# The D x term as a diagonal matmul in TensorE's sum, and the first norm's statistics from two accumulating ScalarE passes

**Profiler page.** The page is one execution under the profiler, slowest core; times in us unless marked ns, Lnnn a source line. Parts: engine busy times, 40 slices in busy tenths (PEclk is TensorE's granted clock), DMA queues, the critical chain, the costliest instruction groups (busy, mean ns, idle before and its releaser), DMA issues. The chain is left out here.

```text
span 4509.6 us, 36981 instructions
## 1 busy us (share of the span) xinstructions
PE 3828.4 (85%) x8720; PEld 1617.5 (36%) x8720; DVE 4190.0 (93%) x3437; ACT 3109.1 (69%) x6741; POOL 3576.7 (79%) x2651
## 2 busy tenths in 40 slices
PE   5678998989889898988979889798988979899766
PEld 2233433434333343433434333343433334343322
DVE  2599999999999999999999999999999999999994
ACT  3676767677686776768677676766767677676652
POOL 1487887878888888888878888888888888788793
PEclk7898999989999899999989999999999989899889
DMA  2302012130211213012121301213021121301200
GB/s 70 113 26 106 28 36 101 43 106 28 99 40 42 99 38 106 30 51 90 38 104 35 111 24 40 99 40 106 32 75 63 43 98 38 108 28 34 87 14 14
DMA packets 126153, 279.89 MB, mean 62 GB/s; under 512 B 23392, under 2 KB 23392, under 8 KB 125936
## 3 DMA queue, kind: packets, MB, share of 16 engines
q1 hardware_dynamic: 125936, 277.54, 18.5%
HBM read 242.85 MB, written 34.64 MB: 62 GB/s over the span
## 5 line engine op out<-in xcount | busy, mean ns | idle before, releaser
L501 POOL TENSOR_TENSOR bx<-u,b_all 128x1024 f32<-128x1024 f32 x1024 | 2411.0, 2358 | 633.7 <-DVE hs L1126 607.2
L1126 DVE TENSOR_TENSOR_SCAN hs<-hs,bx 128x1024 f32<-128x1024 f32 x1024 | 2343.8, 2289 | 63.1 <-ACT hs L667 48.1
L857 PE MATMUL ys<-prod,ident 128*128 128x512 f32 x3584 | 1760.6, 629 | 274.5 <-DVE prod L1103 193.6
L667 ACT ACTIVATE hs<-dt,neg_a 128x512 f32<-128x512 f32 x2048 | 1331.8, 682 | 33.1
L1103 DVE TENSOR_TENSOR prod<-hs,c_all 128x1024 f32<-128x1024 f32 x1024 | 1245.6, 1216 | 36.3 <-issue 21.5
L857 PEld LDWEIGHTS ys<-prod,ident 128*128 128x128 f32 x3584 | 687.0, 199 | 1233.5 <-issue 777.5
L663 ACT ACTIVATE states<-hs 128x2 f32<-128x2 f32 x1022 | 170.9, 167 | 915.2 <-DVE prod L1103 911.9
L817 PE MATMUL pre_bank<-xnT,w_in 128*128 128x512 f32 x1024 | 469.6, 602 | 2.1 <-ACT zs L740 2.1
L817 PE MATMUL xb<-xnT,w_in 128*128 128x512 f32 x1024 | 465.2, 597 | 3.9 <-ACT zs L740 2.1
L817 PE MATMUL post_bank<-w_out,zs 128*128 128x512 f32 x1024 | 460.5, 593 | 5.3 <-DVE post_x L992 2.9
L817 PE MATMUL pre_bank<-ffn_wT,pre_qT 128*128 128x512 f32 x512 | 305.5, 753 | 113.9 <-ACT xnT L719 112.2
(11 more groups left out here) (118 smaller groups left out, 3528.8 us busy)
## 6 DMA issues: line engine op xcount, KB each, us to landing
w_in<-in_L_attn_W_in SPq DMA_DIRECT2D x256, 256.0 KB, 2.6
b_all<-params_d SPq DMA_DIRECT2D x128, 512.0 KB, 7.2
c_all<-params_d SPq DMA_DIRECT2D x128, 512.0 KB, 7.1
pre_x<-in_L_attn_x SPq DMA_DIRECT2D x64, 256.0 KB, 2.8
skip_d<-pre_l SPq DMA_DIRECT2D x64, 256.0 KB, 2.0
post_x<-skip_d SPq DMA_DIRECT2D x64, 256.0 KB, 2.7
out_dram<-post_x SPq DMA_DIRECT2D x64, 256.0 KB, 2.1
dt_raw<-params_d SPq DMA_DIRECT2D x16, 256.0 KB, 3.5
```

Source lines behind the costliest of these rows:

```text
L501: pool.tensor_tensor(bx[:, (m + 1) % 2, :, :], u[:, k % 2, :].rearrange("p (o t) -> p o t", o=1).to_broadcast((P, 2, BT)), b_all[:, 2 * q: ...
L667: act.activation(hs[:, n % RING, h, :], dt[:, k % 2, :], ACT.Exp, scale=neg_a[:, k, 2 * q + h:2 * q + h + 1]).then_inc(decay_ready, 1)
L857: ins = pe.matmul(ys[:, :], ident[:, :], prod[:, pair % PRODS, h, :], start=i + h == 0, stop=i + h == PAIRS)
L1126: dve.tensor_tensor_scan(hs[:, m % RING, :, :].rearrange("p h t -> p (h t)"), hs[:, m % RING, :, :].rearrange("p h t -> p (h t)"), bx[:, m ...
```

**Starting point.**

| | before |
|---|---|
| median of 3 runs | 4510.5 us |
| profiled execution, its span | 4512.92 us, 4509.6 us |
| VectorE busy | 4190.0 us (93%) |
| TensorE busy, weight loads beside it | 3828.4 us (85%), 1617.5 us |
| GpSimd busy | 3576.7 us (79%) |
| ScalarE busy | 3109.1 us (69%) |
| scan on VectorE, x1024 | 2343.8 us, 2289 ns each |
| product with C on VectorE, x1024 | 1245.6 us, 1216 ns each |
| idle of VectorE before the scan | 63.1 us, 48.1 of it for ScalarE's decays |

**Task.**

```python
x = x + 0.5 * ffn(layernorm(x))        # fp6 block quantisation, then a 512x512 product
x = x + mamba(layernorm(x))
x = x + 0.5 * ffn(layernorm(x))

# mamba, D_INNER 1024, D_STATE 16
xn = rmsnorm(x, norm_w)
x_proj, z = split(xn @ W_in)
xc = silu(causal_depthwise_conv(x_proj))
dt_raw, B, C = split(xc @ W_x)          # 1, 16, 16 columns
dt = softplus(dt_raw * w_dt + b_dt)
h = exp(dt * A) * h + dt * B * xc       # scan over the steps, 16 states per channel
y = sum over n of h * C
y = y + xc * D_param
y = y * silu(z)
out = y @ W_out + residual
```

**Change tried.** D becomes eight diagonal 128x128 matrices, made once by GpSimd from the identity. TensorE begins each chain's sum with diag(D) times x, so all eight pairs are added to what stands in `ys`; VectorE's gate keeps one instruction, the product with silu(z). The first norm's mean and variance come from two passes of ScalarE with a running sum, one slot apart, the second squared around the mean; both write their unused output into the tile `q`, and the first waits until TensorE has transposed the tile before. VectorE's two statistics instructions go. The Relu of the softplus is written into `u` instead of a tile of its own, and small tiles are put together into one.

```diff
-STATS, MOMENTS, ABSMAX, RSCALE = range(1, 5)
+ABSMAX, RSCALE = range(1, 3)
-PRE_MEAN, PRE_LN, PRE_ROOT, PRE_SHIFT = range(1, 5)
+PRE_TOTAL, PRE_MEAN, PRE_SQUARES, PRE_LN, PRE_ROOT, PRE_SHIFT = range(1, 7)
...
+            for k in range(CH):
+                pool.tensor_scalar(d_diag[:, k, :], ident[:, :], d_par[:, k:k + 1], None, ALU.mult)\
+                    .then_inc(pool_consts, 1)
...
-                pool.tensor_tensor(dt[:, p, :], dt[:, p, :], dt_pos[:, :], ALU.add).then_inc(dt_ready, 1)
+                pool.tensor_tensor(dt[:, p, :], dt[:, p, :], u[:, p, :], ALU.add).then_inc(dt_ready, 1)
...
+            def pre_total(t, x):
+
+                base = t * PRE_SHIFT
+                wait(act, pre.trans, t)
+                act.activation(pre.q[:, :], x[:, :], ACT.Identity, accum_out=pre.total[:, :]).then_inc(pre.act, 1)
+                act.wait_ge(pre.act, base + PRE_TOTAL)
+                act.activation(pre.minus_mean[:, :], pre.total[:, :], ACT.Copy, scale=-1.0 / DM).then_inc(pre.act, 1)
+
+            def pre_squares(t, x):
+
+                act.wait_ge(pre.act, t * PRE_SHIFT + PRE_MEAN)
+                act.activation(pre.q[:, :], x[:, :], ACT.Square, bias=pre.minus_mean[:, :],
+                               accum_out=pre.squares[:, :]).then_inc(pre.act, 1)
+
             def pre_norm(t):
 
                 base = t * PRE_SHIFT
-                act.wait_ge(pre.dve, t * PRE_DVE + MOMENTS)
-                act.activation(pre.minus_mean[:, :], pre.mv[:, 0:1], ACT.Copy, scale=-1.0).then_inc(pre.act, 1)
-                act.activation(pre.ln_var[:, :], pre.mv[:, 1:2], ACT.Ln, bias=ln_eps[:, :]).then_inc(pre.act, 1)
+                act.wait_ge(pre.act, base + PRE_SQUARES)
+                act.activation(pre.ln_var[:, :], pre.squares[:, :], ACT.Ln, scale=1.0 / DM, bias=ln_eps[:, :])\
+                    .then_inc(pre.act, 1)
...
-                    wait(act, dt_ready, g)
-                    act.activation(dt_pos[:, :], dt_raw[:, :], ACT.Relu, scale=w_dt[:, c:c + 1],
+                    wait(act, bx_ready, (g - 1) * PAIRS)
+                    act.activation(u[:, p, :], dt_raw[:, :], ACT.Relu, scale=w_dt[:, c:c + 1],
...
             def pre_part(nb, par, m):
+                j = tile_starting(m, X_STATS, PRE_STEP)
+                if j is not None:
+                    act.wait_ge(x_loaded[j % 2], (nb * (TILES // 2) + j // 2 + 1) * 16)
+                    pre_total(nb * TILES + j, pre.x[j % 2])
                 j = tile_starting(m, X_RSTD, PRE_STEP)
                 if j is not None:
+                    pre_squares(nb * TILES + j, pre.x[j % 2])
                     pre_norm(nb * TILES + j)
...
                 if i == 0:
-                    wait(pe, gate_dve, (b * CH + k) * 2)
+                    pe.wait_ge(xc_ready, b * CH + k + 1)
+                    wait(pe, gate_dve, b * CH + k)
+                    pe.matmul(ys[:, :], d_diag[:, k, :], xc(b % B_SZ, k), start=True, stop=False)
...
-                    ins = pe.matmul(ys[:, :], ident[:, :], prod[:, pair % PRODS, h, :], start=i + h == 0,
-                                    stop=i + h == PAIRS)
+                    ins = pe.matmul(ys[:, :], ident[:, :], prod[:, pair % PRODS, h, :], start=False,
+                                    stop=i == PAIRS - 1 and (added or h == 1))
...
-            def moments(f, x, base):
-                dve.bn_stats(f.stats[:, :], x[:, :]).then_inc(f.dve, 1)
-                yield
-                wait(dve, f.dve, base + STATS)
-                dve.bn_aggr(f.mv[:, :], f.stats[:, :]).then_inc(f.dve, 1)
-                yield
...
             def pre_steps(nb, par, m):
 
-                j = tile_starting(m, X_STATS, PRE_STEP)
-                if j is not None:
-                    base = (nb * TILES + j) * PRE_DVE
-                    tile_of_buffer = nb * (TILES // 2) + j // 2
-                    dve.wait_ge(x_loaded[j % 2], (tile_of_buffer + 1) * 16)
-                    wait(dve, pre.dve, base)
-                    yield from moments(pre, pre.x[j % 2], base)
...
             def gate(g, k, par):
 
-                y, x, z = ys[:, :], xc(par, k), zs[par % 2][:, k, :]
+                z = zs[par % 2][:, k, :]
                 dve.wait_ge(summed, (g + 1) * PAIRS)
-                dve.wait_ge(xc_ready, g + 1)
-                dve.scalar_tensor_tensor(out=y, in0=x, scalar=d_par[:, k:k + 1], in1=y, op0=ALU.mult,
-                                         op1=ALU.add).then_inc(gate_dve, 1)
-                yield
-                dve.wait_ge(gate_dve, 2 * g + 1)
                 dve.wait_ge(zs_ready, g + 1)
-                dve.tensor_tensor(z, y, z, ALU.mult).then_inc(gate_dve, 1)
+                dve.tensor_tensor(z, ys[:, :], z, ALU.mult).then_inc(gate_dve, 1)
                 yield
```

More of the change, by code:

```diff
@@ L96, with __init__ @@
 class Ffn:
-    def __init__(self, sb, sem, name, own_q, two_pass):
+    def __init__(self, sb, sem, name, own_q):
         f32 = mybir.dt.float32
@@ L105, in __init__ @@
         self.qT = sb(f"{name}_qT", [P, KM, P], f32)
[L106 to L115, removed]
+        columns = sb(f"{name}_columns", [P, 6], f32)
+        self.minus_mean, self.ln_var, self.rstd, self.shift, self.total, self.squares = (
+            columns[:, i:i + 1] for i in range(6))
         self.act = sem(f"{name}_act")
@@ L132, in __init__ @@
         self.x, self.xn = x, xn
[L133 to L139, removed]
+        columns = sb("mid_columns", [P, 10], f32)
+        self.total, self.squares, self.minus_mean, self.gain = (columns[:, i:i + 1] for i in range(4))
+        self.ln_vars, self.roots, self.shifts = (columns[:, i:i + 2] for i in (4, 6, 8))
         self.dve = sem("mid_dve")
@@ L173, in build @@
         d_par = sb("d_par", [P, CH])
[L174 to L177, removed]
+        d_diag = sb("d_diag", [P, CH, P])
+        constants = sb("constants", [P, 4])
+        ln_eps, ln_rms_eps, minus_tiny, reset = (constants[:, i:i + 1] for i in range(4))
         b_all = sb("b_all", [P, NS, BT])
@@ L185, in build @@
         dt = sb("dt", [P, 2, BT])
-        dt_pos = sb("dt_pos", [P, BT])
         u = sb("u", [P, 2, BT])
@@ L199, in build @@
         tails = sb("tails", [P, B_SZ, CH, DCONV - 1])
-        pre, post = Ffn(sb, sem, "pre", own_q=True, two_pass=False), Ffn(sb, sem, "post", own_q=False, two_pass=True)
+        pre, post = Ffn(sb, sem, "pre", own_q=True), Ffn(sb, sem, "post", own_q=False)
         mid = SecondNorm(sb, sem, x=w_in[1][:, :, :].rearrange("p k c -> p (k c)"), xn=conv_in[:, DCONV - 1:])
@@ L284, in xc_free @@
         def xc_free(g, c):
-            return (g - (1 if c < SHARED else 2) * CH + 1) * 2
+            return g - (1 if c < SHARED else 2) * CH + 1
         def in_bank(c):
@@ L807, in _ @@
             pe.wait_ge(set_act, 2 + KM)
+            pe.wait_ge(pool_consts, 5 + CH)
             def transposes(bank, src, done):
@@ L895, in post_part @@
                             pe.wait_ge(w_out_loaded, 16)
-                            pe.wait_ge(gate_dve, (pb + 1) * CH * 2)
+                            pe.wait_ge(gate_dve, (pb + 1) * CH)
                             pe.wait_ge(params_ready, min(pb + 2, BLOCKS))
@@ L1041, in pre_steps @@
                     dve.wait_ge(softplus, (g + 1) * SP_STEPS)
-                    dve.tensor_tensor(dt[:, 0, :], dt[:, 0, :], dt_pos[:, :], ALU.add).then_inc(dt_ready, 1)
+                    dve.tensor_tensor(dt[:, 0, :], dt[:, 0, :], u[:, 0, :], ALU.add).then_inc(dt_ready, 1)
                     yield
```

**After the run.** The edit cost 1.2% of the run time.

The changed kernel takes 4562.85 us (median of 4 runs, 4562.15 to 4563.83) against 4509.22 us before (median of the 4 runs beside it): a ratio of 1.0119, 95% interval 1.0106 to 1.0133. The forecast was 4392 us.

A forecast was written before the change was run, and what follows sets the result against it. VectorE was taken to bound the kernel where the change acts, busy 32.76 of 33 us in the steady window. The sum was 4510.5 - 148 + 30 = about 4392 us, with 4350 to 4435 us holding it 8 times in 10.

The forecast's parts named there:

- 148 us saved: VectorE: D x multiply-add in 128 gates, 93.5 us, and the first norm's statistics, 54.5 us, removed; together 148 us.
- 30 us lost to ScalarE's later decays and to one full stretch of TensorE: 20 to 35 us more scan waits for decays, partly overlapping about 30 us not coming through in TensorE's full stretch.
- Nearly all was on the path that sets the end: VectorE: all of the D x saving and most of the statistics saving lie inside the scan's blocks; 148 us together.
- "80 us" on TensorE: D x work added to TensorE: one 128x512 matmul per chain, 128 x 0.626 = 80 us.
- "92 us" with room on ScalarE: Two passes over each of 64 tiles, 128 x 0.722 = 92 us; ScalarE has room overall but works in order.
- 20 to 35 us of waits: ScalarE passes put in front of decays make the scan late: 20 to 35 us more than the 48.1 us already waited.
- The prediction's own case for the other side: ScalarE's passes and transpose wait delay decays 2.6 us per tile, giving back 166 us: 4530 us; slower given 0.05.

**Why the prediction was wrong.**

**The main cause.** The saving on VectorE was worth 85 us, and the work that it moved cost 139 us: 63 us for the D x matmuls on TensorE and 76 us for the two passes on ScalarE. The numbers are from three runs: with both added works left out the kernel took 4426.89 us (before: 4512.26), with the matmuls put back to that 4489.94 us, with the passes put back 4503.06 us. The sum, -85.4 + 63.1 + 76.2 = +53.9 us, meets the measured loss of 53.6 us. The last two runs stood beside another series of the kernel before (4511.11 us); taken from that the two prices are 64 and 77 us, so they hold to a few us.

The forecast had 148 us saved, 30 us lost to ScalarE's later decays and to one full stretch of TensorE, and no term for the matmuls added. So its miss of 171 us is 63 us of saving that did not come, 63 us of matmuls, and 46 us more for the passes.

**"Nearly all was on the path that sets the end": this step failed.** The forecast took VectorE's busy time, 93% over the span and 32.76 of 33 us in one window, for a limit everywhere, and counted all 148 us of the instructions removed. With nothing added elsewhere only 85 us came. The lengths were nearly right. Where VectorE sets the pace, the time from one scan to the next fell by 0.79 us where a D x instruction went (4.70 to 3.91 us in slot 25 of the 64 slots of a block) and by 0.66 us where a pair of statistics instructions went (4.12 to 3.46 in slot 51); for 128 and 64 of them that is about 143 us, as an estimate. But in part of each block another engine sets the pace. In slots 9 to 12 ScalarE was busy 16.83 of 17.18 us before the change, and with less work on VectorE and none added the four slots still took 17.3 us on the mean (17.20 before). What one slot saved, a later one took back: with nothing added, slots 4, 10, 12, 19 and 38 were longer than before by 0.91, 0.16, 0.71, 1.07 and 0.79 us, together 3.6 us a block or about 58 us in 16 blocks, which is the size of the gap between 143 and 85. The Trainium skill says in "Perfetto Trace Analysis", section "Optimization Strategy", that the most-contended engine can change over time and the gaps are to be looked at within a regime; the windows of this case agree, with ScalarE at 98% in one stretch and TensorE at 100% (33.00 of 33 us) in another, under averages of 69% and 85%.

**The matmuls, "80 us" on TensorE: too small, and without a term in the sum.** The forecast priced one instruction per chain of 128 channels, 128 x 0.626 us. Each call is two instructions: 256 of them, 83.1 + 66.7 = 149.8 us by the same measure. The trace of before could have told it: the sum over n is 112 calls in each of 16 blocks, 1,792 calls, and stood as 3584 instructions. At the end they cost 63 us, though TensorE's busy share is 86%. The largest part is paid where TensorE has no gap, in slots 27 to 30 (19.07 us with the matmul, 17.24 without it, the passes left out of both) and slot 38 (7.73 against 6.87), where ScalarE waits for TensorE's product with the next decays, which the scan reads, behind that wait. Another 1.1 us a block is paid in slots 13 to 19 (29.11 against 28.00).

**The passes, "92 us" with room on ScalarE and 20 to 35 us of waits: size about right, place wrong.** With the reads of the sums they take 108.9 us, and ScalarE is only 70% busy, but at a tile's two slots they stood where ScalarE was full: slots 9 to 12 took 1.7 us longer with them (18.98 against 17.30, no matmul in either) and slots 0 to 4 1.6 us longer (22.09 against 20.52). With the passes removed and their two waits kept, the changed kernel lost 73 us.

The waits that the forecast counted were those of the scan for ScalarE's decays. They grew by 120 us, three to six times the 20 to 35 us. But only 37 us came when the passes alone were put back (90.3 to 127.3 us), close to what had been counted for them. 42 us came with nothing added (48.1 to 90.3), by VectorE's lighter load alone, and 41 us with the matmuls alone (90.3 to 131.7). What was not counted for the passes is a second route: a pass also stands ahead of the two evacuations of PSUM for which TensorE waits, TensorE then sums late, and VectorE's product, which writes into a ring of four, must wait for that sum. These waits went from 34.0 to 55.7 us with the passes put back alone, and to 45.4 us with the matmuls alone.

The prediction's own case for the other side, passes that delay the decays of each of 64 tiles by 2.6 us and end at 4530 us, was its strongest way to a slower kernel, to which it gave a chance of 0.05. It named the right kind of wait for the passes, but they cost 76 / 64 = 1.2 us a tile, and the matmuls' price was not in it.

**What stayed open.** Either part alone was slower than before too, by 14 us (D x) and 20 us (statistics), together less than the 53.6 us of both. Why was not isolated. If the added works cost the same there, the savings alone would be 49 us (63 - 14) and 56 us (76 - 20); but 56 us is more than the 54.5 us that the statistics instructions had taken by their lengths, and more than the 42 us that 64 pairs give at 0.66 us, so the passes must have cost less there, and the 49 and 56 us are not measurements. Passes in other slots, or behind the evacuations, were not tried.

**What to carry to other kernels.**

A busy share near 100% on the average doesn't make an engine the limit of every stretch: before work is taken off it, cut one period into its stretches and see which engine is solid in each, since there the saving is waited away. Work moved to an engine with "room" is paid for when it lands in program order ahead of something that the loaded engine waits for (here 76 us of 109 on ScalarE and 63 of 150 on TensorE), so look at the slot it goes to, not at the share. And count instructions in the profile against calls in the program before pricing one more call.

**What the runs showed of the hardware.**

- A 128x512 f32 matmul call stands as two instructions of 592 ns that start 0.43 us apart when TensorE runs without a gap at a granted clock of 1.00: eight took 3.60 us, so a call is about 0.86 us of TensorE. Where the granted clock had fallen to 0.50 while TensorE stood idle, and rose to 1.00 about 4.4 us after they began, eight took 5.88 us.
- A ScalarE pass with a running sum brings a separate read of 187 to 188 ns; the plain pass over 128x512 took 620 ns and the squared one with a bias column 707 ns.
- On VectorE an instruction that doesn't need the result of the one ahead starts 0.08 to 0.09 us before that one ends, and one that needs it starts 0.03 us after. So what a removed instruction gives back is not its length: a D x instruction of 0.73 us gave 0.79, a pair of statistics instructions of 0.67 and 0.18 us gave 0.66.
